# Attention and expert layers on one core: the residual's turn a batch later, the halves of the value product swapped, VectorE and GpSimd reordered

**Profiler page.** One profiled execution on the slowest core, in us unless ns is written; L12 is line 12 of the kernel. 1 busy time (PEld: TensorE's weight loads), 2 busy tenths in 40 slices (PEclk: granted clock), 3 DMA queues, 4 the chain that ended last, 5 costly groups with the idle time before them and its releaser, 6 DMA issues.

```text
span 1975.8 us, 36686 instructions
## 1 busy us (share of the span) xinstructions
PE 1815.7 (92%) x10100; PEld 1326.8 (67%) x10101; DVE 1347.8 (68%) x3010; ACT 973.8 (49%) x3881; POOL 682.8 (35%) x888
## 2 busy tenths in 40 slices
PE   7998998899998999799998999899998999799995
PEld 5887777566667778566666777665666777665653
DVE  4668889654567888744466888764466789855456
ACT  5646776522226776622225777632224777642221
POOL 4752112530035562430034663421023555321014
PEclk9999999899999999899998999799999999999998
DMA  6424541446653541445663552436663552245666
GB/s 166 123 63 148 160 114 39 135 122 147 150 142 116 168 143 39 124 121 144 144 157 96 172 163 53 114 94 151 145 165 90 163 165 77 68 115 142 148 158 167
DMA packets 304449, 252.27 MB, mean 128 GB/s; under 512 B 156066, under 2 KB 275572, under 8 KB 304180
## 3 DMA queue, kind: packets, MB, share of 16 engines
q1 hardware_dynamic: 289960, 214.63, 40.9%
q0 software_dynamic: 13952, 35.33, 6.4%
q10 hardware_dynamic: 380, 0.38, 0.1%
HBM read 137.32 MB, written 73.05 MB: 106 GB/s over the span
## 4 chain that ended last, share of the span: by engine, by line
PE 67%; DVE 15%; ACT 9%; issue 4%; DMA 3%; POOL 1%; SPq 1%; DVEq 0%; POOLq 0%; ACTq 0%
PE ps L982 22%; PE ps L1010 12%; PE ps L865 7%; PE ps L948 6%; ACT parena L1322 5%; PE ps L895 5%; PE ps L921 4%; DVE rope L1647 2%; PE ps L873 2%; ACT parena L1314 2%; DVE parena L1679 2%; PE ps L847 2%; DVE rope L1651 2%; DVE qk L1649 2%; PE ps L890 2%
## 5 line engine op out<-in xcount | busy, mean ns | idle before, releaser
L982 PE MATMUL ps<-arena,xeT 128*128 x1120 | 508.9, 594 | 2.6 <-ACT xeT L1357 2.6
L1314 ACT ACTIVATE parena<-ps,nmax 112x112 f32<-112x112 f32 x1024 | 345.3, 389 | 115.6 <-DVE nmax L1667 115.6
L982 PEld LDWEIGHTS ps<-arena,xeT 128*128 128x128 f32 x1120 | 211.3, 191 | 201.1 <-issue 194.8
L628 POOL TENSOR_TENSOR qk<-qk,rope 128x448 f32<-128x448 f32 x128 | 145.7, 1138 | 506.9 <-DVE rope L1651 506.9
L1367 ACT ACTIVATE parena<-ps,er 128x512 f32<-128x512 f32 x140 | 96.2, 687 | 416.2 <-PE ps L982 412.9
L607 POOL DMA_INDIRECT y_in<-sorted_y,pos x114 | 112.2, 984 | 493.9 <-DMA sorted_y<-tarena 388.4
L865 PE MATMUL ps<-xnT,wqk_s 128*128 128x224 f32 x1280 | 266.1, 357 | 5.9 <-DVE qk L1661 3.3
L1314 ACT ACTIVATION_READ_ACCUMULATOR parena<-ps,nmax 112x1 f32 x1024 | 247.5, 242 | 0.0
L865 PEld LDWEIGHTS ps<-xnT,wqk_s 128*128 128x128 f32 x1280 | 236.0, 190 | 16.7 <-DVE qk L1661 4.3
L948 PE MATMUL ps<-wo_s,oT 128*112 128x256 f32 x1024 | 239.5, 388 | 0.0
L1959 DVE SCALAR_TENSOR_TENSOR parena<-parena,ps 128x512 f32<-128x512 f32 x140 | 96.1, 687 | 188.2 <-ACT parena L1367 188.0
(11 more groups left out here) (214 smaller groups left out, 2872.1 us busy)
## 6 DMA issues: line engine op xcount, KB each, us to landing
probT<-tarena SPq DMA_DIRECT2D x576, 64.0 KB
sorted_y<-tarena SPq DMA_DIRECT2D x140, 128.0 KB
xe<-sorted_x SPq DMA_DIRECT2D x132, 130.0 KB, 2.5
arena<-in_L_ffn_wg_dram SPq DMA_DIRECT2D x32, 512.0 KB, 3.9
arena<-in_L_ffn_wu_dram SPq DMA_DIRECT2D x32, 512.0 KB, 4.7
arena<-in_L_ffn_wd_dram SPq DMA_DIRECT2D x32, 512.0 KB, 5.6
hid_d<-tarena SPq DMA_DIRECT2D x240, 64.0 KB, 1.9
tarena<-hid_d SPq DMA_DIRECT2D x60, 256.0 KB, 2.8
```

Of the source, the lines that this page charges most:

```text
L628: pool.tensor_tensor(q, q, rope[m % 2][:, :], ALU.add).then_inc(g_rope, 1)
L982: last = pe.matmul(ps[:, bank, :], xeT[u][:, k, :], w[:, bass.ds(e * 1024 + k * 512, 512)], start=(k == 0), stop=(k == KD - 1))
L1314: last = act.activation(prob[0:S, n, 0:S], ps[0:S, bank, h * S:h * S + S], ACT.Exp, bias=nmax[:, b % 2, n:n + 1], scale=-1.0, accum_out=rs ...
```

**Starting point.**

| what | before |
| --- | --- |
| median of 3 runs | 1975.88 us (1975.77 to 1979.82) |
| the profiled execution, its own time | 1977.63 us |
| its span in the trace | 1975.8 us |
| TensorE matmul busy | 1815.7 us, 92% |
| VectorE busy | 1347.8 us, 68% |
| ScalarE busy | 973.8 us, 49% |
| GpSimd busy | 682.8 us, 35% |
| mean granted TensorE clock | 0.965 of full speed |
| mean of one rotary addition on GpSimd (line 628) | 1138 ns |

**Reference program.**

```python
for l in range(4):
    res = x
    h = rms(x, ln1_w[l])
    h = attention(h, wq[l], wk[l], wv[l], wo[l], cos, sin, causal_bias)   # rotary, 16 heads, 4 key heads
    x = clip(res + h, -100, 100)
    res = x
    h = rms(x, ln2_w[l])
    h = moe(h, wr[l], wg[l], wu[l], wd[l])       # top 2 of 8, gates normalized
    x = clip(res + h, -100, 100)

def moe(x, wr, wg, wu, wd):
    topv, topi = top_k(softmax(x @ wr), 2)
    comb = ...                                   # normalized top two, spread over the experts
    return sum(comb[..., e:e+1] * ((silu(x @ wg[e]) * (x @ wu[e])) @ wd[e]) for e in range(8))
```

**Patch.** The residual of batch b-3, not b-2, is turned in step b, ahead of the projections, and ScalarE copies it between the two halves of the exponents. The value product does its second half first, and only its first half waits for VectorE's addition. VectorE does two rotary loads in a row, then both reciprocals, then the scaling; two routing pieces move behind other work of their step. GpSimd mixes after the rotary additions of the step, and waits for the first transpose of the probabilities (`d_turn`).

```diff
+HALVES = (1, 0)
 # GpSimd
                     if more:
                         add_rotated(l, g + 1, 4 if odd else 1)
-                    if l and b + LEAD < B:
-                        rows_in(l, b + LEAD)
                     if more and not odd:
                         add_rotated(l, g + 1, 2)
+                    if l and b + LEAD < B:
+                        pool.wait_ge(d_turn, l * 32 + 2 * b + 1)
+                        rows_in(l, b + LEAD)
 # TensorE, weigh(b)
-                    if 0 < b < B - 1:
-                        pe.wait_ge(d_wo, l * B + b)
                     if b == B - 1:
                         pe.wait_ge(m_xT, l * NT + 2)
-                    for p in range(2):
-                        if p and b:
-                            pe.wait_ge(a_t2, l * B + min(b, B - 2))
+                    for p in HALVES:
+                        if p and b > 1:
+                            pe.wait_ge(a_t2, l * B + b - 1)
+                        if not p and 0 < b < B - 1:
+                            pe.wait_ge(d_wo, l * B + b)
 # TensorE, out_project
-                def out_project(b, p):
-                    pe.wait_ge(a_ot, l * 32 + 2 * b + p + 1)
+                def out_project(b, n):
+                    p = HALVES[n]
+                    pe.wait_ge(a_ot, l * 32 + 2 * b + 2)
 # TensorE, iteration(b)
+                    if b > 2:
+                        pe.wait_ge(a_ot, l * 32 + 2 * b - 2)
+                        turn_x(b - 3)
                     if more and not odd:
                         pe.wait_ge(a_t1, l * B + 2 * (g + 1) + 2)
                         heads_of(l, g + 1, 0, 4)
...
                     if b > 2:
-                        pe.wait_ge(a_ot, l * 32 + 2 * b - 3)
                         route_logits(b - 3)
...
-                    if b > 1:
-                        turn_x(b - 2)
 # ScalarE, iteration(b)
                     if b:
                         exponents(l, b, 0)
+                        if b > 2:
+                            copy_out(b - 3)
                         exponents(l, b, 1)
...
                     scale_probs(l, b)
-                    if b > 1:
-                        copy_out(b - 2)
 # VectorE
                 def sums(b, p):
                     dve.wait_ge(a_exp, l * 32 + 2 * b + p + 1)
                     hs = slice(8 * p, 8 * p + 8)
+                    ins = dve.reciprocal(rrec[:, hs], rsum[:, b % 2, hs])
                     if p:
-                        dve.reciprocal(rrec[:, hs], rsum[:, b % 2, hs]).then_inc(d_sum, 1)
+                        ins.then_inc(d_sum, 1)
                     else:
-                        step(dve.reciprocal(rrec[:, hs], rsum[:, b % 2, hs]))
-                        step(dve.tensor_tensor(prob[0:S, hs, 0:S], prob[0:S, hs, 0:S], bc(rrec[:, hs], 2, [S, 8, S]), ALU.mult))
+                        step(ins)
+
+                def scale_first(b):
+                    step(dve.tensor_tensor(prob[0:S, 0:8, 0:S], prob[0:S, 0:8, 0:S], bc(rrec[:, 0:8], 2, [S, 8, S]), ALU.mult))
...
-                    if b == RANK_STEP + 2:
-                        place_first(1)
                     if b == MID_STEP + 1:
                         tiles_of_middle()
                     if more:
                         rotate(step, l, g + 1, 3 if odd else 0, 5 if odd else 4)
+                        rotate(step, l, g + 1, 4 if odd else 1, 4 if odd else 5)
                     sums(b, 0)
-                    if more:
-                        rotate(step, l, g + 1, 4 if odd else 1, 4 if odd else 5)
                     sums(b, 1)
+                    scale_first(b)
                     if b > 2:
                         take_logits(b - 3)
                     if b > 1:
                         add_attention(b - 2)
                     if b > 2:
                         top_two(b - 3)
+                    if b == RANK_STEP + 2:
+                        place_first(1)
...
                     turn_probs(b, 0)
                     if b == RANK_STEP:
                         factors(0)
-                    if b == RANK_STEP + 1:
-                        starts_of_first()
                     if more and not odd:
                         rotate(step, l, g + 1, 2, 4)
                     turn_probs(b, 1)
+                    if b == RANK_STEP + 1:
+                        starts_of_first()
```

More of the change, by code:

```diff
@@ L948, in out_project @@
                         last = pe.matmul(ps[0:S, bank, c:c + D], oT[:, p, i * S:i * S + S], wo_s[:, 4 * p + i, :],
-                                         start=(p == 0 and i == 0), stop=(p == 1 and i == 3))
-                    if p:
+                                         start=(n == 0 and i == 0), stop=(n == 1 and i == 3))
+                    if n:
                         last.then_inc(p_wo, 1)
@@ L1146, in layer @@
                 up(0, 0, e0, wu_s, 1, m_u)
+                pe.wait_ge(a_ot, l * 32 + 2 * B - 2)
+                turn_x(B - 3)
                 pe.wait_ge(d_rt, l * NPART + 2)
                 up(1, 1, e1, wg_s, 2, m_g)
-                pe.wait_ge(a_ot, l * 32 + 2 * B - 3)
                 route_logits(B - 3)
@@ L1156, in layer @@
                 turn_x(B - 2)
-                pe.wait_ge(a_ot, l * 32 + 2 * B - 1)
+                pe.wait_ge(a_ot, l * 32 + 2 * B)
                 turn_tile(2, 0, 2)
@@ L1325, in layer, with copy_outputs @@
             def layer(l, last_layer):
-                def copy_outputs(b, p):
-                    act.wait_ge(p_ot, l * 32 + 2 * b + p + 1)
+                def copy_outputs(b, n):
+                    p = HALVES[n]
+                    act.wait_ge(p_ot, l * 32 + 2 * b + n + 1)
                     act.activation(oT[:, p, :], ps[:, weigh_bank(b, p), 0:GN], ACT.Copy).then_inc(a_ot, 1)
@@ L1454, in layer @@
                 tanh(0, 0)
+                copy_out(B - 3)
                 tanh(1, 1)
```

**After the run.** The edit cost 5.6% of the run time.

The changed kernel takes 2086.48 us (median of ten runs, 2081.46 to 2090.82) against 1975.82 us before: the ratio is 1.0556, 95% interval 1.0537 to 1.0576, so it is slower by 110.7 us. The forecast was 2050 us in a range of 2005 to 2090. The two groups of rows ahead of the prediction have these counterparts.

A forecast was written before the change was run, and what follows sets the result against it. The prediction took TensorE as close to its limit in attention, but held up by delayed exponents. To the time before it added 89 us for late mixes, less some 15 us taken back: 2050 us, range 2005 to 2090.

The forecast's parts named there:

- The mix delays ScalarE's square: Layers 1 to 3: later GpSimd mixes delay the exponents, 18 x 4.1 + 15 x 1.0 = 89 us lost, passed on to TensorE.
- 15 us of that sum are the odd batches': Odd batches, layers 1 to 3: the mix waits for the first transpose, exponents start 1.0 us later, 15 times.
- Some 15 us come back, for slack and for the waits removed: Whole kernel: some 15 us of the 89 us lost were taken back for slack and removed waits.
- The strongest way to the other side: All four attentions: late mixes hidden, wait before the turn falls, 4 x 12.4 = 50 us, for 1926 us; faster 0.08.
- the 50 us of that sum: TensorE's wait before the residual's turn, 12.4 us in the third layer's attention, falls in all four layers.

**Why the prediction was right, and which terms were off.**

The kernel became slower, by 110.7 us (1975.82 to 2086.48 us), and the main cause is the one the prediction named: GpSimd's late mix of the expert rows. With the mix alone put back to its old place the changed kernel took 2006.93 us, 79.6 us less; with the late mix alone the kernel before became 86.0 us slower (2058.68 against 1972.67 us).

- *The mix delays ScalarE's square, and with it the exponents of the next batch, by 4.1 us after an even batch (18 times) and 1.0 us after an odd one (15 times): 89 us.* The total is close (79.6 and 86.0 us in the two pairs), and the even batches carry it: put on these 18 alone, it is 4.4 to 4.8 us each, an estimate. Taking the delay as passed on to TensorE held: against the changed kernel with the mix put back, TensorE's idle time is 68.5 us longer and its busy time 12.7 us. In the third layer after the change the mix followed a rotary addition that ended at 1246.39 us and ended itself at 1250.69 us; the maxima of the next batch were there at about 1247.3 us, and the exponents began at 1251.13 us, 3.8 us later. ScalarE's wait before the square rose from 26.5 us to 126.4 us over the kernel, and no other wait of an engine for GpSimd's work grew by more than 0.7 us. No run moved the square itself, so that the whole delay goes through it is read from the trace, not shown by an experiment. The Trainium skill, PSUM — Partial Sum Buffer, Engine vs sequencer instructions, says that ScalarE's queue is strictly first in, first out; the trace agrees, as exponents with their data at hand stood behind that square.
- *15 us of that sum are the odd batches', since their mix waits for the first transpose.* This term was too large. Without the wait for the transpose the kernel took 2091.98 us, no less than with it, and ScalarE still stood 123.7 us before the square, in 18 waits, where it had stood 126.4 us in 33. After an odd batch the square waited 0.42 us in the trace. In the even batches the explicit wait holds nothing up: the rotary addition ahead of the mix comes later than the transpose.
- *Some 15 us come back, for slack and for the waits removed.* This is the step that failed, with the wrong sign. With the mix put back, what is left of the change costs 34.3 us (2006.93 against 1972.67 us). The prediction saw that the residual's copy now stands among the exponents and that the logits would wait for it, but gave that no time of its own. It is a second cost: TensorE waited 140.7 us ahead of the logits in the whole kernel, 1.8 us before the change. Putting the copy ahead of both halves of the exponents, one call moved on ScalarE, took 86.3 us off the kernel with the mix put back, and 70.3 us off the change as made.
- *What was not in the sum at all is TensorE's clock.* After a wait of 4.88 us ahead of the logits, the output projection ran at a granted clock of 0.71 and took 5.13 us; after a wait of 0.57 us it ran at 1.00 and took 3.69 us. Over the kernel its 1024 matmuls took 298.6 us instead of 239.5 us. That is 59.1 us more for the same work. Not all of it is new: before, the value product stood behind the wait for the turn, and it took 135.1 us then and 117.7 us after. TensorE's busy time as a whole rose by 24.0 us (1815.7 to 1839.7 us), an estimate of what the clock cost on balance.
- *The strongest way to the other side: the mixes are hidden, the wait before the turn falls, and the time is 1926 us.* The mixes were not hidden. But with the mix put back and the copy ahead of the exponents the kernel took 1920.59 us, 52.1 us less than before: the turn a batch later with its copy in that place, the swapped halves and VectorE's order, as a whole, are a gain of about that size. How it divides among them was not tried, so its nearness to the 50 us of that sum may be chance. The wait before the turn, 45.7 us in the whole kernel before, did go.

The forecast of 2050 us lies 36 us too low because of the copy's place: with the copy ahead of the exponents, and the mix late, the kernel took 2016.22 us. That the range still held the time is owed to its width and not to the sum: two of the ten runs lie above 2090 us.

**To carry to other kernels.**

When work on an engine off the critical path is moved later, look for who reads its result next: an in-order engine that takes it at the start of its step holds up everything behind that read, even if the read itself (here a square of 0.42 us) is not urgent. When a copy is moved, ask which matmul stands behind it, and put it where its input is ready, not between two halves of a long run. A wait that a change puts in front of TensorE is to be priced with the slower matmuls behind it (here 59.1 us in one group), less what a wait taken away elsewhere gives back (24.0 us were left on balance). And a change made of several parts can hide a gain, here 52 us once the copy was moved and the mix put back, behind two losses that are larger.

**What the hardware showed beyond that.**

A wait of 1.78 us ahead of the logits could already be followed by a slow projection: in the changed kernel with the mix put back its 16 matmuls took 5.37 us, in a stretch at a granted clock of 0.67, against 3.69 us without the wait. It was not always so. In that kernel's trace 17 projections stood behind a wait of 1.56 to 1.85 us; 14 of them took 5.37 us, and three took 3.69 us. And a GpSimd product with one scalar per partition took 0.93 us for 112 x 256 values, while the clip of the same shape with two constants took 0.40 us at the least and 0.65 us as the median of the kernel after. With two such products to a mix, the scaling by the gates is 1.9 us of its 4.3 us, more than the two additions (0.73 us each).
